# An eight-core language-model tower: front part by halves of the tokens, other weight DMAs, remainders of weights in waits

## What was changed

Embedding, encoder, waves, scores and retrieval are ordered by halves `j` of the tokens (both sequences together) instead of by whole sequences. ScalarE casts the tokens, and its queue issues one DMA instead of three. Each input row of `w1` goes to two neighbouring partitions by one DMA over 128 partitions instead of two over 64, and small gains and the operand `Xhl` are laid out to match. Remainders `w1l` 0 and 1 are computed between the normalizations of the retrieval, and number 2 after the first operands of the experts. The counts of `keep_warm` in the front part change.

```diff
 WARM_START, WARM_TABLES, WARM_EMB, WARM_TURNS, WARM_WAVES, WARM_EXPERTS, WARM_AGAIN, WARM_LAYERS, WARM_SECOND, WARM_LAST = (
-    5, 3, 4, 1, 3, 3, 9, 4, 3, 1)
+    4, 1, 3, 1, 4, 3, 9, 4, 3, 1)
...
-        Xhl = sb("Xhl", [P, NJ, NS, 2, D])
+        Xhl = sb("Xhl", [P, NJ, NS, D, 2])
...
+        paired = sb("paired", [P, 4 * E])
+        gw = paired[:, 0:2 * E].rearrange("p (m e) -> p m e", m=2)
+        lng, lnb = paired[:, 2 * E:3 * E], paired[:, 3 * E:4 * E]
+        lnb_own = sb("lnb_own", [P, E, E])
...
+        def part(t, j):
+            return t.rearrange("p (s j t) -> p s j t", s=NS, j=NJ)[:, :, j, :]
+        def pair(t):
+            return t.rearrange("p (s t) -> p s t", s=NS)
+        def enc1_ps(s, j):
+            return PS[:, (2, 6)[j] + s, 0:P]
+        def enc2_ps(kind, j):
+            return PS[:, (4 + kind, kind)[j], 0:NS * P]
+        first_ps, across_ps, second_ps = PS[:, 5, 0:NS * P], PS[:, 0, 0:NS * P], PS[:, 3, 0:NS * P]
+        def kinds(j):
+            return (0, 1) if j == 0 else (1, 0)
...
             sp.dma_start(early[:, 0:width], a["early"][:, 0:width]).then_inc(moves_in, 16)
+            sp.dma_start(pp_i[:, :], a["itok"].unsqueeze(0)).then_inc(step_in, 16)
             sp.dma_start(early[0:PPROWS, width:], a["early"][0:PPROWS, width:]).then_inc(steps_in, 16)
             sp.dma_start(wa0[:, :], a["wa0"]).then_inc(wa0_in, 16)
             sp.dma_start(moev[:, :], a["moev"]).then_inc(moev_in, 16)
+            sp.dma_start(rows0[:, :], a["rows0"].partition_broadcast(P)).then_inc(rows0_in, 16)
+            def each_row_twice(src):
+                return src.unsqueeze(1).broadcast_to([D, 2, src.shape[-1]])
+            sp.dma_start(paired[:, :], each_row_twice(a["moev"][0:D, 48:80])).then_inc(paired_in, 16)
             for m in range(2):
-                for s in range(NS):
-                    hs = slice(s * D, (s + 1) * D)
-                    sp.dma_start(w1r[m][hs, :, :].rearrange("p e n -> p (e n)"), a[f"w1e{m}"]).then_inc(w1_in[m], 16)
+                sp.dma_start(w1r[m][:, :, :].rearrange("p e n -> p (e n)"),
+                             each_row_twice(a[f"w1e{m}"])).then_inc(w1_in[m], 16)
...
+            reciprocal_root(0, guarded, 1, root)
+            pool.wait_ge(paired_in, 16)
+            step(gp.tensor_scalar(lnb_own[:, :, :], lnb.unsqueeze(2).broadcast_to([P, E, E]), 0.5, None, ALU.mult))
...
             act.dma_start(tok_i[:, :], a["x"].unsqueeze(0)).then_inc(tok_in, 16)
-            act.dma_start(pp_i[:, :], a["itok"].unsqueeze(0)).then_inc(step_in, 16)
-            act.dma_start(rows0[:, :], a["rows0"].partition_broadcast(P)).then_inc(rows0_in, 16)
...
+            act.wait_ge(tok_in, 16)
+            ac.copy(tok_f[:, :].bitcast(F32R), tok_i[:, :]).then_inc(tok_f_ready, 1)
+            act.wait_ge(moves_in, 16)
+            ac.activation(moves, moves, ACT.Relu).then_inc(moves_ready, 1)
             act.wait_ge(step_in, 16)
             ac.copy(pp_f[:, :].bitcast(F32R), pp_i[:, :]).then_inc(pp_f_ready, 1)
-            act.wait_ge(moves_in, 16)
-            ac.activation(moves, moves, ACT.Relu).then_inc(moves_ready, 1)
-            act.wait_ge(tab_made, 3)
             for k, rows in enumerate((P, VOCAB2, PPROWS)):
-                ac.copy(tab[0:rows, k, :], tab_ps[0:rows, k * D:(k + 1) * D]).then_inc(tab_read, 1)
-            act.wait_ge(embt_made[0], 1)
-            ac.copy(tile(HT, 0), embt_ps(0)).then_inc(ht_ready[0], 1)
+                act.wait_ge(tab_made, k + 1)
+                ac.copy(tab[0:rows, k, :], tab_ps[k][0:rows, :]).then_inc(tab_read, 1)
+            for j in range(NJ):
+                act.wait_ge(embt_made[j], 1)
+                ac.copy(tile(HT, j), embt_ps(j)).then_inc(ht_ready[j], 1)
...
-                act.wait_ge(enc1_made, s + 1)
-                ac.activation(Gk[:, s * S:(s + 1) * S], enc1_ps(s), ACT.Gelu, bias=vec[:, 0:1]).then_inc(enc1_read, 1)
-            for s in range(NS):
-                for kind in range(2):
-                    act.wait_ge(enc2_made, 2 * s + kind + 1)
-                    ac.activation(Ph[:, kind, s * S:(s + 1) * S], enc2_ps(kind, s), ACT.Tanh,
+            for j in range(NJ):
+                act.wait_ge(enc1_made, j + 1)
+                ac.activation(part(Gk[:, :], j), PS[:, (2, 6)[j]:(2, 6)[j] + NS, 0:P], ACT.Gelu,
+                              bias=vec[:, 0:1]).then_inc(enc1_read, 1)
+            for j in range(NJ):
+                for i, kind in enumerate(kinds(j)):
+                    act.wait_ge(enc2_made, 2 * j + i + 1)
+                    ac.activation(part(Ph[:, kind, :], j), pair(enc2_ps(kind, j)), ACT.Tanh,
                                   bias=vec[:, 1 + kind:2 + kind]).then_inc(enc2_read, 1)
-            for s in range(NS):
-                t = slice(s * S, (s + 1) * S)
-                for kind in range(2):
-                    act.wait_ge(phase_ready, 2 * s + kind + 1)
-                    ac.activation(Ph[:, kind, t], Ph[:, kind, t], ACT.Sin, scale=turn[:, 4:5],
+            for j in range(NJ):
+                for i, kind in enumerate(kinds(j)):
+                    act.wait_ge(phase_ready, 2 * j + i + 1)
+                    ac.activation(part(Ph[:, kind, :], j), part(Ph[:, kind, :], j), ACT.Sin, scale=turn[:, 4:5],
                                   bias=turn[:, 5:6]).then_inc(wave_ready, 1)
             ac.preload_act_table(ACT.Gelu)
-            act.wait_ge(moev_in, 16)
-            act.wait_ge(w1_in[0], NS * 16)
-            upper(range(0, 5))
+            act.wait_ge(paired_in, 16)
+            act.wait_ge(w1_in[0], 16)
+            upper(range(0, 4))
...
+            def one_hot(k, j):
+                rows = (P, VOCAB2, PPROWS)[k]
+                src = pp_ps if k == 2 else tok_ps[0:rows, :]
+                key = (p_, iota_f[0:VOCAB2, 1:2], iota_f[0:PPROWS, 2:3])[k]
+                ve.tensor_scalar(part(hot[0:rows, k, :], j), part(src, j), key, None,
+                                 ALU.is_le if k == 2 else ALU.is_equal).then_inc(hot_ready, 1)
             dve.wait_ge(tok_spread, 1)
-            ve.tensor_scalar(hot[:, 0, :], tok_ps, p_, None, ALU.is_equal).then_inc(hot_ready, 1)
-            ve.tensor_scalar(hot[0:VOCAB2, 1, :], tok_ps[0:VOCAB2, :], iota_f[0:VOCAB2, 1:2], None,
-                             ALU.is_equal).then_inc(hot_ready, 1)
+            one_hot(0, 0)
             ppT = pp_steps
             dve.wait_ge(steps_in, 16)
             ve.tensor_copy(ppR[:, 0:1], ppT[:, 0:1]).then_inc(steps_ready, 1)
             ve.tensor_tensor(ppR[:, 1:9], ppT[:, 31:249:31], ppT[:, 0:218:31], ALU.subtract).then_inc(steps_ready, 1)
             ve.tensor_tensor(ppR[:, 9:10], ppT[:, 255:256], ppT[:, 248:249], ALU.subtract).then_inc(steps_ready, 1)
+            one_hot(1, 0)
             dve.wait_ge(pp_spread, 1)
             dve.wait_ge(pad_ready, 2)
-            ve.tensor_scalar(hot[0:PPROWS, 2, :], pp_ps, iota_f[0:PPROWS, 2:3], None, ALU.is_le).then_inc(hot_ready, 1)
-            step(ve.tensor_scalar(turn[:, 1:2], p_, 64.0, -64.0, ALU.is_ge, ALU.mult))
-            step.settle()
-            step(ve.tensor_tensor(turn[:, 2:3], p_, turn[:, 1:2], ALU.add))
-            step(ve.tensor_scalar(turn[:, 3:4], turn[:, 1:2], 1.0 / 256, 0.25, ALU.mult, ALU.add))
+            one_hot(2, 0)
+            for k in range(3):
+                one_hot(k, 1)
...
-                    ve.tensor_copy(Xhl[:, j, :, 0, :].bitcast(F32R), cols(tile(Xe, j))).then_inc(hi_ready, 1)
+                    ve.tensor_copy(Xhl[:, j, :, :, 0].bitcast(F32R), cols(tile(Xe, j))).then_inc(hi_ready, 1)
...
+            dve.wait_ge(sc_made, 1)
+            ve.tensor_tensor(Sc[:, :, 0:P], pair(first_ps), row(causal[:, 0:P], NS), ALU.mult).then_inc(sc_read, 1)
             dve.wait_ge(sc_made, 2)
-            ve.tensor_tensor(Sc[:, 0, :], PS[:, 2, 0:S + P], causal[:, :], ALU.mult).then_inc(sc_read, 1)
-            first, second = score_ps(1)
+            ve.tensor_copy(Sc[:, :, P:S], pair(across_ps)).then_inc(sc_read, 1)
             dve.wait_ge(sc_made, 3)
-            ve.tensor_tensor(Sc[:, 1, 0:P], first[:, 0:P], causal[:, 0:P], ALU.mult).then_inc(sc_read, 1)
-            ve.tensor_copy(Sc[:, 1, P:S], first[:, P:S]).then_inc(sc_read, 1)
-            dve.wait_ge(sc_made, 4)
-            ve.tensor_tensor(Sc[:, 1, S:S + P], second, causal[:, S:S + P], ALU.mult).then_inc(sc_read, 1)
+            ve.tensor_tensor(Sc[:, :, S:S + P], pair(second_ps), row(causal[:, S:S + P], NS),
+                             ALU.mult).then_inc(sc_read, 1)
             dve.wait_ge(wa0_in, 16)
             measure(LN_RET, [ret_ps(j) for j in range(NJ)], epos, ret_made, 1)
             for j in range(NJ):
                 norm(LN_RET, j, Xn, normed[j])
+                lower([j])
             turned_out(LN_RET, wa0[:, A_VEC + 3:A_VEC + 4], wa0[:, A_VEC + 4:A_VEC + 5])
-            lower(range(0, 3))
...
+                if m == 0:
+                    lower([2])
...
+            pe.wait_ge(moves_in, 16)
+            pe.wait_ge(moves_ready, 1)
```

(152 more changed lines are left out.)

4 lines of the change are left out of this document (removed).

## What the kernel has to compute

```python
# x, itok: (16, 256) int32; D=64, E=8 experts, HID=256, 4 layers
pp   = floor(31 * (1 - min(x / max(itok, 1), 1)))            # index into pp_table
h    = einsum(concat(relu(move_table[x]), pp_table[pp]), W) + b   # (16, 256, 64)
# wave attention
kp   = tanh(gelu(h @ Wk1 + bk1) @ Wk2 + bk2) * freq * pi     # qp alike with Wq1, Wq2
ret  = real(sum(cumsum(exp(1j*kp)[..., None] * V, axis=1) * exp(-1j*qp)[..., None], axis=2))
h    = h + layernorm(ret / sqrt(pos * K)) @ Wo + bo
h    = moe(h)      # layernorm, top 2 of 8 experts, gelu MLP 64 -> 256 -> 64
for l in range(4): # linear attention with 8 heads, then MLP 64 -> 256 -> 64
    h = h + linear_attention(layernorm(h)); h = h + mlp(layernorm(h))
h    = moe2(h)     # top 2 of 8 experts, relu MLP
```

## Baseline

| | before |
|---|---|
| median of 3 runs | 133.5 us (133.47 to 133.57) |
| profiled execution, own time | 133.47 us |
| its span, slowest core | 131.8 us (all cores 131.7 to 131.8) |
| granted TensorE clock | 1.0 (one core 0.997) |
| TensorE busy | 119.8 us, 91% of the span |
| VectorE busy | 86.0 us, 65% |
| ScalarE busy | 72.3 us, 55% |
| GpSimd busy | 33.9 us, 26% |
| DMA | 6.78 MB, nearly all in the first 30 us |

### Profiler output for the unedited kernel

One profiled execution on the slowest core, in us unless ns is written; L12 is line 12 of the kernel. 1 busy time (PEld: TensorE's weight loads), 2 busy tenths in 40 slices (PEclk: granted clock), 3 DMA queues, 4 the chain that ended last, 5 costly groups with the idle time before them and its releaser, 6 DMA issues.

```text
span 131.8 us, 2271 instructions; the slowest of 8 cores (131.7 to 131.8 us)
## 1 busy us (share of the span) xinstructions
PE 119.8 (91%) x738; PEld 83.8 (64%) x745; DVE 86.0 (65%) x351; ACT 72.3 (55%) x153; POOL 33.9 (26%) x61
## 2 busy tenths in 40 slices
PE   5989899899999999988999799979997998999992
PEld 1375465565667666666866586748685767657751
DVE  6865566687964528777668766975787676351461
ACT  3212389855999970743805471357235515969610
POOL 7834500427007702704130404040403040000000
PEclk9999999999999999999999999999999999999999
DMA  2999999920000000000000000000000000000001
GB/s 74 212 216 257 346 372 218 207 77 5 0 2 5 0 0 0 2 0 0 5 0 0 0 0 0 5 0 0 0 2 0 5 0 0 0 0 2 5 0 40
DMA packets 2112, 6.78 MB, mean 51 GB/s; under 512 B 530, under 2 KB 946, under 8 KB 1588
## 3 DMA queue, kind: packets, MB, share of 16 engines
q1 hardware_dynamic: 1952, 6.56, 18.3%
q10 hardware_dynamic: 148, 0.08, 0.4%
HBM read 6.50 MB, written 0.13 MB: 50 GB/s over the span
## 4 chain that ended last, share of the span: by engine, by line
PE 63%; DVE 21%; ACT 6%; issue 5%; POOL 2%; DVEq 0%; ACTq 0%
PE PS L1161 12%; PE PS L1173 9%; DVE mom L697 4%; PE PS L1010 4%; PE PS L1338 4%; PE PS L1051 4%; PE PS L1331 3%; PE PS L1041 2%; DVE Xn L732 2%; PE PS L1271 2%; DVE var L711 2%; PE PS L1294 2%; DVE Cen L712 2%; POOL rt L436 2%; DVE Qn L967 2%
## 5 line engine op out<-in xcount | busy, mean ns | idle before, releaser
L436 POOL TENSOR_TENSOR rt<-var,power 128x2 f32<-128x2 f32 x28 | 19.0, 695 | 60.1 <-DVE var L711 41.8
L544 ACT ACTIVATE Hd<-PS,moev 128x512 f32<-128x512 f32 x32 | 19.9, 696 | 4.4 <-PE PS L1161 4.1
L1173 PE MATMUL PS<-Hd,w2m 128*64 128x256 f32 x128 | 16.2, 388 | 0.1
L1010 PE MATMUL PS<-warm 128*128 128x512 bf16 x42 | 14.0, 451 | 1.8 <-DVE warm L635 1.5
L1161 PE MATMUL PS<-SA,w1h 128*128 128x512 f32 x32 | 13.3, 416 | 0.0
L884 DVE SCALAR_TENSOR_TENSOR Tmp<-PS,moev,Wb 128x256 f32<-128x256 f32 x12 | 5.8, 483 | 11.2 <-PE PS L1173 8.6
L1161 PE MATMUL PS<-SA,w1l 128*128 128x512 f32 x32 | 12.7, 396 | 0.0
L1173 PEld LDWEIGHTS PS<-Hd,w2m 128*64 128x64 f32 x128 | 8.5, 136 | 5.7 <-ACT Hd L544 1.7
L697 DVE BATCH_NORM_STATS2 mom<-PS 128x6 f32<-128x128 f32 x24 | 7.1, 295 | 6.0 <-PE PS L1338 4.1
L1010 PEld LDWEIGHTS PS<-warm 128*128 128x128 bf16 x49 | 5.1, 117 | 6.6 <-issue 3.3
L1051 PE MATMUL PS<-ident,Xn 128*128 128x128 f32 x20 | 6.3, 316 | 3.2 <-DVE Xn L732 2.9
(11 more groups left out here) (236 smaller groups left out, 255.9 us busy)
## 6 DMA issues: line engine op xcount, KB each, us to landing
w1r<-in_w1e SPq DMA_DIRECT2D x4, 512.0 KB, 13.7
w2m<-in_w2e SPq DMA_DIRECT2D x2, 512.0 KB, 16.3
bd<-in_bd SPq DMA_DIRECT2D x1, 1024.0 KB, 12.3
f<-in_f SPq DMA_DIRECT2D x1, 1024.0 KB, 12.5
wa<-in_wa SPq DMA_DIRECT2D x1, 386.5 KB, 9.1
f<-in_f SPq DMA_DIRECT2D x1, 256.0 KB, 12.3
rows<-in_rows SPq DMA_DIRECT2D x1, 256.0 KB, 18.1
early<-in_early SPq DMA_DIRECT2D x1, 157.0 KB, 2.3
```

Of the source, the lines that this page charges most:

```text
L436: gp.tensor_tensor(rt[:, slot, c], var[:, slot, c], power[:, c], ALU.pow).then_inc(done[j], 1)
L544: ac.activation(Hd[:, i % HBUFS, c, :], up_bank(e, c), ACT.Gelu if m == 0 else ACT.Relu, bias=b1a[:, m, e, c:c + 1]).then_inc(up_read, 1)
L1010: te.matmul(where, warm[:, 0:P], warm[:, :], start=True, stop=True)
L1173: ins = te.matmul(down_slot(e)[s * D:(s + 1) * D, :], w2m[m][:, e, c * D:(c + 1) * D], Hd[:, i % HBUFS, c, s * S:(s + 1) * S], start=(c == ...
```

## A guess before measuring

The prediction took the front part's serial chain to bound the kernel: 1.5 + 1.1 + 0.5 + 0.7 = 3.8 us, less 0.5 us, gave 3.3 us gained and 130.2 us, range 129.0 to 132.2 us.

## On the chip

The edit hardly moved the run time (-0.25%).

| | before | after |
|---|---|---|
| median of 9 runs each | 133.53 us (133.45 to 133.61) | 133.23 us (133.05 to 133.32) |
| ratio | | 0.9975, 95% interval 0.9967 to 0.9984 |
| profiled execution, own time | 133.47 us | 133.23 us |
| spans of its eight cores | 131.7 to 131.8 us | 129.1 to 131.5 us |
| first matmul of the expert stage | 32.3 us on every core | 29.7 to 32.1 us |

A forecast was written before the change was run, and what follows sets the result against it.

The forecast's parts named there:

- should reach the end nearly whole: Front part's serial chain, token cast to first expert matmul: what it gives up was claimed to arrive almost undiminished, 3.3 us net.
- Start: Token cast to last embedding input: fewer DMA issues, tables earlier and one-hots by halves bring it from 14.62 to 13.1 us, 1.5 us.
- Encoder: Last embedding input to first tanh, 2.28 us: overlapping halves leaves one Gelu and one matmul pair behind it, saving 1.1 us.
- Tanh, table load and sine: ScalarE's own work from 16.90 to 22.06 us: claimed to stay unchanged.
- Scores: Last sine to last statistics: 2.5 us falls to 2.0 us, as less is left for the last wave, saving 0.5 us.
- reserve: Estimated 0.5 us set against the gains, for remainder 2 before the routing and TensorE reaching the first score matmuls late.
- Remainders of `w1`: Three computations of 1.18 us ahead of the next statistics: two move into a wait for the root, one behind, saving 0.7 us.
- The way to slower that was named: Before the score matmuls, bias products wait for the weights' DMA, giving about 137 us; slower by over 0.2% had chance 0.07.

## Afterwards

### Why the prediction was wrong

The prediction gave 130.2 us with a range of 129.0 to 132.2 us, and "faster" at 0.9. The direction held, the size did not: 133.23 us measured, outside the range, 0.3 us gained instead of 3.3 us.

**The main cause: the sum was made for one core, and the time is that of the slowest of eight.** With the change the cores no longer run alike. The step that failed is the one that took what the front part gives up on one core as the kernel's gain (it "should reach the end nearly whole") and put delays on single cores at nothing: on the fastest cores the gain arrived (span 129.2 us, 2.5 us less than before), on the slowest it did not (131.5 us, 0.3 us less). Two delays make the difference; with both taken out the kernel took 131.40 us. Both were hidden or short while the front part ran later:

- TensorE's clock. Before, it rose from 1.2 to 2.4 GHz between 11.5 and 14 us on all cores and the encoder started at 14.8 us, so the rise was hidden. The changed kernel brings the encoder forward to about 13 us and splits the embedding, which puts a TensorE wait of some 0.4 us at about 10.2 us. Four cores rise before it, by 9.7 us; the other four only at 14 to 16.5 us, inside the encoder, and three of these start the expert stage at 31.2 us instead of 29.7 us (the fourth, with the second delay as well, at 32.1 us). With one matmul on a constant tile put into that wait, the kernel took 131.98 us. With the numbers of such fillers (`keep_warm`) put back as in the kernel before, one core of eight was still late, the encoder began 0.7 us or more later even on the other seven, and the kernel took 133.53 us.
- A shared port. The DMA for the second table (`steps_in`) is issued 0.46 us later, behind that of a token row. On some core it then lands after 5.1 us, and VectorE's small subtraction into `ppR` comes when GpSimd has begun a select of 1.17 us; it takes until that select has ended, 1.16 us instead of 0.15 us, and the embedding starts 0.9 us later. Before, the same subtraction ran at 6.15 us, near the end of that select, and took 0.26 us. With GpSimd's selects held back until the subtraction was done the kernel took 132.52 us. With the two DMAs in the other order the subtraction took 0.15 us on all eight cores, but the token row came late on three of them, and the kernel took 132.71 us.

With the filler matmul in the wait and GpSimd's selects held back together it took 131.40 us, and seven of eight cores or more were within 129.1 to 129.7 us in each execution. So 1.8 of the 3.0 us of the miss lie in these two delays. That they cost time is shown. That one matmul in this wait brings the late rise forward is shown for this kernel; whether the wait itself, the one matmul more or the fillers taken out earlier count most, and how the chip decides, is left open.

The remaining 1.2 us. Of these 0.4 us is that even with both delays taken out the slowest core stands at 129.6 us and not at 129.2 us. The other 0.8 us lies in the terms of the sum, read on a core that neither delay touched:

- Start (tokens cast by ScalarE, tables built first, embedding by halves), 1.5 us forecast: right. The first token matmul came at 3.39 us instead of 3.90 us. The embedding matmuls began at 6.77 us instead of 8.27 us, and the last encoder input was ready at 13.01 us instead of 14.62 us, 1.6 us.
- Encoder, 1.1 us forecast from overlapping the halves: wrong, 0.4 us. From that input to the first tanh 1.9 us passed instead of 2.28 us. The prediction had left only one Gelu and one matmul pair behind the last input. But the first tanh belongs to half 0, and its own chain of matmul, Gelu and matmul takes 2.0 us from its first matmul, which stood in TensorE's queue behind the second transpose and two fillers. With these fillers taken out beside both delays the first tanh came 0.1 to 0.2 us earlier and the kernel took 131.15 us; what the transpose in front of it costs no run shows.
- Tanh, table load and sine stay at 5.16 us: right.
- Scores, 0.5 us forecast: wrong in sign. From the last sine to the last statistics 2.77 us passed instead of 2.50 us. TensorE reached the first scores only at 19.7 us, behind five bias products and fillers, though the waves of half 0 (the first two of the four sines) had been ready since about 19.1 us; then three VectorE instructions of 0.42 us each follow one another (timeline of core 0 of the kernel after):

```profile
18.01 2.07 ACT L538 ACTIVATE Ph<-Ph,turn 128x256 f32<-128x256 f32 x4
...
19.69 1.50 PE L1131 MATMUL PS<-Ph 128*128 128x128 f32 x12
...
20.40 0.42 DVE L834 TENSOR_TENSOR Sc<-PS,causal 128x256 f32<-128x256 f32 x1 [1.31 <-PE PS L1131]
20.78 0.42 DVE L836 COPY Sc<-PS 128x256 f32<-128x256 f32 x1
```

That this order costs the 0.3 us is read from the trace; no run took these fillers out. The prediction had put the delay into its reserve and did not take it off the term.

- Remainders of `w1` moved out of the way of the next statistics, 0.7 us forecast: right, 0.84 us. Between the two sets of statistics 2.76 us pass (22.85 to 25.61 us) instead of 3.60 us (24.56 to 28.16 us).
- The reserve of 0.5 us was partly not needed: the third remainder in front of the routing cost nothing, as start of the expert stage and span both fell by 2.5 us.

So that core's gain is 1.6 + 0.4 - 0.3 + 0.8 = 2.5 us against 3.3 us net. The way to slower that was named, bias products waiting for the weights' DMA, did not happen: they ran from 16.55 us on that core, and on none of the eight did TensorE wait in front of them. The way in which the gain was really lost, delays that strike single cores, was not on the list.

One program on eight cores of one execution changed level at points from 9 to 16.5 us. The Trainium skill, page "TensorE: Matmul & The Clock Gate", section "Part 1: The HAM clock gate", states that the array is at half rate by default, that activity releases the throttle, and that the monitor behind this runs freely, so that one and the same kernel changes at another point from run to run. The trace agrees, with those eight cores. Before, the change lay 1 to 3 us ahead of the encoder; asking where it lay would have shown that an encoder 1.6 us earlier starts ahead of the latest changes. It would not have shown the whole loss, since on four cores the change itself moved back, to 14 us and later.

### What to carry to other kernels

In a program on many cores, read the spans of all cores, before and after: a delay that in each execution strikes any one of the cores is paid every time, and a front part that gets shorter can move into events that used to be hidden, such as the clock's rise or another engine's long instruction on a shared port. When a stage is moved earlier, list what used to be over by then. Splitting a stage into halves shortens only what stands behind the last input; the first half's own chain must be laid beside it, in the order in which the engines' queues hold it.

### What the runs showed of the hardware

- The same program changed TensorE's level at between 9 and 16.5 us over eight cores of one execution, with a granted clock that read 1.00 throughout; the level was to be seen only in the durations (three matmuls of 512 columns in 0.81 or 1.49 us). With one more matmul in a wait of 0.4 us no core of the profiled execution changed later than about 13 us.
- A VectorE instruction on 32 x 8 elements took 1.16 us beside a GpSimd select of 1.17 us that had begun 0.02 us before it, and 0.15 us without.
- A DMA of 48 KB issued at 1.69 us, behind one of 2 KB, had its data used from 4.56 us on one core to 5.14 us on another of the same execution, and as late as 5.50 us in a further run; issued ahead of the small one, at 1.23 us, its data was used by 4.63 us on all eight cores, and the small one became the late one on three.
